# The second attention in eight blocks of four heads and one query tile

### What is the reference?

```python
def _L0_attn_b_ref(x, W_q, W_k, W_v, W_o, W_down_kv, W_up_k, W_up_v):
    ...
    latent_kv = (k + v) @ W_down_kv
    k_rec = (latent_kv @ W_up_k).reshape(b, s, H, HD).transpose(0, 2, 1, 3)   # 16 heads of 8
    v_rec = (latent_kv @ W_up_v).reshape(b, s, H, HD).transpose(0, 2, 1, 3)
    scores = jnp.einsum('bhqd,bhkd->bhqk', qh, k_rec) / math.sqrt(d)
    decay = jnp.exp(-LAMBDA_DECAY * jnp.abs(t[:, None] - t[None, :]))
    scores = scores * decay[None, None, :, :]
    attn = jax.nn.softmax(scores, axis=-1)
    out = jnp.einsum('bhqk,bhkd->bhqd', attn, v_rec)
```

### What was edited?

The second attention no longer goes through `attention_phase` with `DecayedScores` but through a function of its own, `decayed_attention`. Its unit is a block: four heads and one of the two query tiles. A block has 8 S units, 9 exps of 512 columns, its own maxima (4 rows in place of 8), its own accumulator bank (two in turn) and its own division. ST and PV matmuls are 128 columns wide. `AHEAD` is 8 in place of 13, and a block's S units and MT are put in at the latest right before its first ST.

```diff
--- before.py
+++ after.py
@@ -174,8 +174,8 @@
                     norm_phase(nc, phase("norm3", norm, "norm1"), x_tok, KT, w, xnT, bank)
                 project_second(nc, phase("project2", scope, "project1"), w, xnT, v_group, q_flat, q_stack, keys, bank)
             with ExitStack() as scope:
-                attention_phase(nc, phase("attention2", scope, "attention1"), DecayedScores(w, q_stack, k_stack), w, v_group,
-                                attn_tok, bank, keys=keys)
+                decayed_attention(nc, phase("attention2", scope, "attention1"), w, q_stack, k_stack, v_group, attn_tok, bank,
+                                  keys)
             xh, xl = (lb(s, [P, OWN * P], F16) for s in ("xh2", "xl2"))
             score = lb("score2", [P, OWN, E], F32)
             with ExitStack() as scope:
...
+def decayed_attention(nc, ph, w, q_stack, k_stack, v_group, attn_tok, bank, keys):
+    ident = w["ident"]
+    scale = C ** -0.5 / QS ** 2
+    blocks = [(g, i) for g in range(NG) for i in range(OWN)]
+    NB = len(blocks)
+    S_BANKS, ST_BANKS, O_BANK = 3, 3, 6
+    LAG, AHEAD, RATE = 2, 8, 1.2
+    PROBS = LAG + 2
+    STACKS = HG // PER2
...
+    def pieces(i, part):
+        cut, end = (i + 1) * P, OWN * P
+        if part:
+            return [(BANK, T, 0)]
+        return [(0, cut, 0)] + ([(T + cut, T + end, cut)] if cut < end else []) + [(end, BANK, end)]
+    units = [(h, part) for h in range(HG) for part in range(2)]
+    def segments(i):
+        return [(i, i), (KT + i, i), (KT + 1, 1) if i == 0 else (0, 0)] + [(j, j) for j in range(OWN, KT)]
+    steps = []
+    for b, (g, i) in enumerate(blocks):
+        some = segments(i)
+        steps += [(b, 0, [[(h, *some[x], x * P) for x in range(4)] for h in range(HG)]),
+                  (b, 1, [[(h, *some[x], (x - 4) * P) for x in range(4, 8)] for h in range(HG)]),
+                  (b, 2, [[(h, *some[8], h * P) for h in range(HG)]])]
+    PARTS = 3
+    NS = len(steps)
+    exps_before = [0]
+    for _, _, some in steps:
+        exps_before.append(exps_before[-1] + len(some))
+    def selects_before(n):
+        return 2 * -(-n // PARTS)
+    order = [("S", 0, u, 0) for u in range(len(units))] + [("MT", 0, 0, 0)]
+    todo = []
+    for b, (g, i) in enumerate(blocks):
+        if b:
+            if i == 0:
+                todo += [("K", g, j, 0) for j in range(len(keys.jobs(g)))]
+            todo += [("S", b, u, 0) for u in range(len(units))] + [("MT", b, 0, 0)]
+    cost = {"ST": 1, "PV": 2, "ON": 1}
+    span = NB * (9 * cost["ST"] + PARTS * cost["PV"] + cost["ON"]) / RATE
+    done, passed = 0, 0
+    def catch_up(needed=0):
+        nonlocal done
+        upto = max(needed, min(len(todo), int(AHEAD + (len(todo) - AHEAD) * passed / span)))
+        some = todo[done:max(done, upto)]
+        done = max(done, upto)
+        return some
+    for n in range(NS + LAG):
+        items = [("ST", n, i, 0) for i in range(len(steps[n][2]) if n < NS else 0)]
+        if n >= LAG:
+            items[2:2] = [("PV", n - LAG, 0, 0)]
+            if n > LAG and (n - LAG) % PARTS == 0:
+                items.append(("ON", (n - LAG) // PARTS - 1, 0, 0))
+        for item in items:
+            first = item[0] == "ST" and n >= PARTS and n % PARTS == 0
+            order += catch_up(todo.index(("MT", n // PARTS, 0, 0)) + 1 if first else 0)
+            order.append(item)
+            passed += cost[item[0]]
+    order.append(("ON", NB - 1, 0, 0))
...
+                elif kind == "ST":
+                    b, s, some = steps[a]
+                    g, i = blocks[b]
+                    if s == 0 and u == 0:
+                        pe.wait_ge(max_loaded[b], 16 * PER2)
+                    t = exps_before[a] + u
+                    if t >= ST_BANKS:
+                        pe.wait_ge(exp_done, t - ST_BANKS + 1)
+                    dst = bank(S_BANKS + t % ST_BANKS)
+                    for h, j, _, col in some[u]:
+                        last = nc.tensor.matmul(dst[:, col:col + P], k(g, h)[:, j * P:(j + 1) * P],
+                                                q(g, h)[:, i * P:(i + 1) * P], start=True, stop=True)
+                    last.then_inc(st_full, 1)
+                else:
+                    b, s, some = steps[a]
+                    g, i = blocks[b]
+                    if s == 0 and b >= 2:
+                        pe.wait_ge(o_ready, b - 1)
+                    pe.wait_ge(exp_done, exps_before[a + 1])
+                    pe.wait_ge(selected, selects_before(a + 1))
+                    flat = [(col // P if s < 2 else 0, h, jv, x, col) for x, segs in enumerate(some) for h, _, jv, col in segs]
+                    for place, h, jv, x, col in sorted(flat):
+                        last = nc.tensor.matmul(
+                            bank(O_BANK + b % 2)[32 * h:32 * h + 32, 0:P], v_group[:, jv, g, h, :],
+                            prob[:, a % PROBS, x, col:col + P], start=s == 0 and place == 0, stop=s == PARTS - 1,
+                            skip_group_check=True)
+                    last.then_inc(pv_done, 1)
...
+            for n, (b, s, some) in enumerate(steps):
+                if n >= PROBS:
+                    act.wait_ge(pv_done, n - PROBS + 1)
+                for i in range(len(some)):
+                    t = exps_before[n] + i
+                    for item in made_before["ST", n, i, 0]:
+                        take_keys(item)
+                    act.wait_ge(st_full, t + 1)
+                    nc.scalar.activation(prob[:, n % PROBS, i, :], bank(S_BANKS + t % ST_BANKS), ACT.Exp, scale=scale)\
+                        .then_inc(exp_done, 1)
+                if n >= PARTS and n % PARTS == LAG - 1:
+                    copy_out(n // PARTS - 1)
+            copy_out(NB - 1)
...
```

More of the change, by code:

```diff
@@ L783, in banks @@
                 [seg(1, 0, 0), seg(3, 0, 384)], [seg(2, 0, 0), seg(6, 1, 256)], [seg(5, 1, 0), seg(7, 1, 384)]]
[L786 to L832, removed]
 def attention_phase(nc, ph, scores, w, v_group, attn_tok, bank, later=None, aside=None, keys=None):
@@ L1255, in _, with q, k, slot_bank @@
                         split((n - 3) // 2)
+def decayed_attention(nc, ph, w, q_stack, k_stack, v_group, attn_tok, bank, keys):
[7 more added lines that the diff above has]
+    STACKS = HG // PER2
+    prob = ph.sb("prob", [P, PROBS, HG, BANK], F32)
+    o_sum = ph.sb("o_sum", [P, 2, P], F32)
+    half_max = ph.sb("half_max", [P, PER2, STACKS, 2], F32)
+    row_max = ph.sb("row_max", [P, HG], F32)
+    max_neg = ph.sb("max_neg", [HG, NB, P], F16)
+    inverse = ph.sb("inverse", [P, NB, HG], F32)
+    junk = ph.sb("junk", [P, S_BANKS + ST_BANKS, BANK], BF16)
+    key_taken = ph.sb("k_high_of_low_rows", [P, keys.TAKEN, BANK], F16)
+    (slot_full, slot_free, st_full, exp_done, pv_done, o_ready, max_ready, inverse_ready, selected, key_taken_ready) = ph.sem(
+        "slot_full", "slot_free", "st_full", "exp_done", "pv_done", "o_ready", "max_ready", "inverse_ready", "selected",
+        "key_taken_ready")
+    max_loaded = [ph.sem(f"max_loaded{b}") for b in range(NB)]
+    def q(g, h):
+        return q_stack[:, g * STACKS + h // PER2, h % PER2, :]
+    def k(g, h):
+        return k_stack[:, g * STACKS + h // PER2, :]
+    def pieces(i, part):
[47 more added lines that the diff above has]
+    order.append(("ON", NB - 1, 0, 0))
+    slots = [item for item in order if item[0] in ("S", "K", "MT", "ON")]
+    number = {item: n for n, item in enumerate(slots)}
+    making = [item for item in order if item[0] == "K"]
+    last_made = {g: [item for item in making if item[1] == g][-1] for g in range(1, NG)}
+    made_before, behind = {}, []
+    for item in order:
+        if item[0] == "K":
+            behind.append(item)
+        elif item[0] == "ST":
+            made_before[item], behind = behind, []
+    NU = len(units)
+    def slot_bank(n):
+        return bank(n % (S_BANKS + ST_BANKS) if n < NU else n % S_BANKS)
+    def slots_before(n):
+        return n - (S_BANKS + ST_BANKS) + 1 if n < NU else max(NU, n - S_BANKS + 1)
+    with nc.Block() as block:
+        @block.sync
+        def _(sp):
+            for b, (g, i) in enumerate(blocks):
+                sp.wait_ge(slot_free, number["MT", b, 0, 0] + 1)
+                for x in range(PER2):
+                    row = PITCH2 * x + ROWS2
+                    sp.dma_start(q_stack[row:row + 1, g * STACKS:(g + 1) * STACKS, x, i * P:(i + 1) * P],
+                                 max_neg[x * STACKS:(x + 1) * STACKS, b, :]).then_inc(max_loaded[b], 16)
+        @block.tensor
+        def _(pe):
+            for kind, a, u, _ in order:
+                if kind in ("S", "K", "MT", "ON"):
+                    n = number[kind, a, u, 0]
+                    at = slot_bank(n)
+                    if slots_before(n) > 0:
+                        pe.wait_ge(slot_free, slots_before(n))
+                if kind == "K":
+                    s, c = keys.jobs(a)[u]
```

(87 more changed lines are left out.)

### What does the profiler show before the change?

One profiled execution on the slowest core, in us unless ns is written; L12 is line 12 of the kernel. 1 busy time (PEld: TensorE's weight loads), 2 busy tenths in 40 slices (PEclk: granted clock), 3 DMA queues, 4 the chain that ended last, 5 costly groups with the idle time before them and its releaser, 6 DMA issues. The chain is left out here.

```text
span 534.9 us, 7984 instructions; the slowest of 8 cores (532.1 to 534.9 us)
## 1 busy us (share of the span) xinstructions
PE 439.7 (82%) x2615; PEld 209.7 (39%) x2615; DVE 343.3 (64%) x945; ACT 305.3 (57%) x562; POOL 200.9 (38%) x242
## 2 busy tenths in 40 slices
PE   1968699999889575999999999958457898865996
PEld 0321133333223362444444444424222544433885
DVE  5499999999400248697566655554787788116664
ACT  2760089999888243446555555535614865854564
POOL 9010016586845110455555555533400110210564
PEclk9976799999999767899999999996975999996898
DMA  5442002222100007100000000000010000000000
GB/s 126 129 108 57 1 1 90 89 90 89 47 0 1 1 1 205 39 1 1 0 2 0 2 0 1 0 2 0 1 39 1 0 2 1 1 2 1 2 1 12
DMA packets 9465, 15.32 MB, mean 29 GB/s; under 512 B 2096, under 2 KB 6576, under 8 KB 9104
## 3 DMA queue, kind: packets, MB, share of 16 engines
q1 hardware_dynamic: 9424, 14.81, 10.2%
HBM read 13.06 MB, written 0.13 MB: 25 GB/s over the span
## 5 line engine op out<-in xcount | busy, mean ns | idle before, releaser
L1085 ACT ACTIVATE prob_attention<-ps 128x512 f32<-128x512 f32 (+1 forms) x224 | 115.0, 593 | 56.6 <-PE ps L1031 56.1
L1585 POOL TENSOR_TENSOR hl_moe<-hidden_moe,hh_moe 128x512 f16<-128x512 f32 (+1 forms) x99 | 98.8, 998 | 100.8 <-ACT hh_moe L1431 99.7
L1431 ACT ACTIVATE hh_moe<-hidden_moe 128x512 f16<-128x512 f32 (+1 forms) x99 | 55.4, 559 | 83.5 <-DVE hidden_moe L1551 81.8
L1551 DVE TENSOR_TENSOR hidden_moe<-ps,gated_moe 128x512 f32<-128x512 f32 (+1 forms) x96 | 57.9, 603 | 62.4 <-DVE gated_moe L1543 48.6
L1006 PE MATMUL ps<-k_stack,q_stack 128*128 128x512 f16 (+3 forms) x304 | 84.1, 358 | 15.0 <-DVE k_stack L1199 3.5
L1031 PE MATMUL ps<-q_stack,k_stack 128*128 128x256 f16 (+3 forms) x352 | 73.1, 302 | 4.0 <-ACT prob_attention L1085 3.2
L1228 POOL TENSOR_SCALAR_AFFINE_SELECT prob_attention<-prob_attention 128x512 f32<-128x512 f32 x48 | 29.5, 635 | 121.9 <-ACT prob_attention L1085 121.9
L1260 PE MATMUL ps<-xl,wh 128*128 128x512 f16 (+1 forms) x198 | 70.9, 358 | 1.9 <-PEq L226 1.7
L1261 PE MATMUL ps<-xh,wl 128*128 128x512 f16 (+1 forms) x198 | 70.8, 358 | 0.0
L1262 PE MATMUL ps<-xh,wh 128*128 128x512 f16 (+1 forms) x198 | 70.5, 356 | 0.0
L1177 DVE TENSOR_REDUCE half_max_attention<-ps 128x1 f32<-128x512 f32 x96 | 62.5, 685 | 1.3 <-PE ps L1006 0.7
(11 more groups left out here) (150 smaller groups left out, 552.8 us busy)
## 6 DMA issues: line engine op xcount, KB each, us to landing
raw_weights_attention<-in_experts SPq DMA_DIRECT2D x11, 576.0 KB, 3.7
w_pick<-in_pick SPq DMA_DIRECT2D x1, 1024.0 KB, 13.8
q_stack<-q_flat SPq DMA_DIRECT2D x16, 64.0 KB, 2.0
w_k_decay<-in_k_decay SPq DMA_DIRECT2D x1, 960.0 KB, 10.3
w_b_wu<-in_b_wu SPq DMA_DIRECT2D x1, 864.0 KB, 6.8
x_first<-in_x SPq DMA_DIRECT2D x2, 256.0 KB, 3.9
x_tok<-in_x_own_order SPq DMA_DIRECT2D x1, 512.0 KB, 15.0
w_b_wq<-in_b_wq SPq DMA_DIRECT2D x1, 512.0 KB, 4.1
```

Source lines behind the costliest of these rows:

```text
L1085: nc.scalar.activation(prob[:, n % PROBS, h, 0:width], bank(S_BANKS + t % ST_BANKS)[:, 0:width], ACT.Exp, scale=scores.scale).then_inc(exp ...
L1431: nc.scalar.activation(hh[:, u % RING, :], hidden[:, u % RING, :], ACT.Copy).then_inc(high_done, 1)
L1551: nc.vector.tensor_tensor(hidden[:, u % RING, :], turn_bank("P", u)[:, 0:width], gated[:, u % RING, :], ALU.mult)\
L1585: nc.gpsimd.tensor_tensor(hl[:, u % RING, :], hidden[:, u % RING, :], hh[:, u % RING, :], ALU.subtract)\
```

### How long did it take before?

| what | value |
|---|---|
| time, median of 3 runs | 536.77 us (536.05 to 537.28) |
| the profiled execution's own time | 536.63 us |
| its span on the slowest core | 534.9 us |
| PE busy | 439.7 us, 82% of the span |
| DVE busy | 343.3 us, 64% |
| ACT busy | 305.3 us, 57% |
| POOL busy | 200.9 us, 38% |
| a copy into the query tile (`q_stack<-q_flat`), issue to landing | 2.0 us |
| granted PE clock, 400 to 405, 405 to 410, 410 to 415, 415 to 420 us | 0.75, 0.50, 0.50, 0.89 |
| granted PE clock, 420 to 480 us | 1.00 |

### Did it help?

The kernel now needs 3.3% more time.

The changed kernel takes 554.27 us (median of 4 runs, 553.8 to 554.59) against 536.41 us for the kernel before. The ratio is 1.0334, 95% interval 1.0321 to 1.0347: slower by 17.9 us, where 530.5 us had been forecast.

The account below looks back on a forecast made before the run. The prediction took VectorE, without slack, and a nearly full PE to bound the second attention. Earlier first exp, some 8 us of joints and a shorter tail end it near 471 us, not 477: 6 us gained, 530.5 us, range 525 to 538.5.

Parts of the forecast that it names:

- An earlier start: Start of the second attention: fewer units ahead of the first exp, which comes at about 403 us, 11 us earlier.
- The work stays: Second attention: work hardly changes; 72 exps of 512 columns for 64 and 16 narrow ones, same 64 score units, 18 key pieces.
- A shorter tail: End of the second attention: the time after the last maxima shrinks from 21 us to about 10.
- Open joints: Between blocks: maxima turned, copied and waited for eight times, not four; uncovered at blocks 4, 6, 7, costing some 8 us.
- The step that failed: Second attention: joints cost some 8 us, so last maxima come at about 461 us and the stage ends near 471.
- VectorE without slack: Second attention: VectorE has about 60 us of work and no slack to take back the time lost at the joints.
- The rival that was named: 128-column matmuls: if weight loads no longer hide, 13 us more PE in transposed scores, 540 us; slower by over 0.2%: 0.22.

### Why was the prediction wrong?

The cause of the slowdown is the order in which the new function puts a block's maxima ahead of the scores that need them, and not the blocks themselves. A block is four heads and one query tile; a turn is the transposition of its row maxima by PE. The new order closes the score units of a block, the turn of its maxima, their negation, the copy into the query tile and the first transposed score up against each other. In the changed kernel PE stood still 8.9 us in five places for the copy and 11.2 us in eight turns for the maxima. With the copy not waited for, and nothing else moved, the kernel took 543.5 us in place of 554.3 us. With the score units moved ahead in the order (the constant RATE, which sets how soon they come, at 1.4 in place of 1.2) it took 543.5 us as well, with no wait for a copy left. With the turns also put off behind two or more items of main work it took 536.7 us, the time of the kernel before (ratio 1.0, 0.9989 to 1.0011). So of 17.9 us some 11 came back with the wait for the copies and 7 with the later turns. Both are more than the stops that went away (8.9 and 5.3 us), and PE's clock had fallen behind such stops. With the copy not waited for, cores with almost the same waits took 80.6 us from the first exp to the last division where the clock fell twice and 77.6 us where it did not. The turns were put off only in the kernel whose score units had been moved ahead, so that the two shares add up in the changed kernel's own order is not shown.

Point by point:

- **An earlier start.** The forecast had the first exp at 403 us in place of 414.3 us. It came at 402.4 us. Right.
- **The work stays.** Forecast: 72 exps, the same score and key units, nearly the same busy times. Measured: ScalarE is busy 305.0 us in place of 305.3 us and VectorE 346.5 us in place of 343.3 us. Right.
- **A shorter tail.** Forecast about 10 us behind the last maxima in place of 21 us. Measured: from 482.7 us to the last division at 495.0 us, 12.4 us. Right in kind and 2 us too short; PE ran at the lower clock there (0.68 from 480 to 490 us).
- **Open joints.** The forecast read from the code that blocks 4, 6 and 7 would have their maxima turned right before their first score, and it priced all the joints at some 8 us. The places were right: ScalarE stood 5.00, 6.33 and 5.01 us ahead of just these blocks. The size was not. Moving the score units ahead, which ended the waits for the copy, gave back 10.7 us (taking away those waits alone 10.8 us). The turns, seven behind the first with 8.5 us of standing in place of three with 2.3 us before, gave back another 6.8 us once they were put off: together 17.5 us. What was missed is that such a stop is paid beyond itself. VectorE runs dry behind PE (3.28 us ahead of block 4), ScalarE behind both, and PE comes back at 1.2 GHz: the products of 1.08 us took 1.94 us.
- **The step that failed** is the price of the joints, 8 us, and with it the last maxima at 461 us. The forecast reached 471 us for the end of the stage as last maxima at 461 us, 5 us later than before, and 10 us of tail; how the 461 us is made up it does not write out. The last maxima came at 482.7 us. Two things were mis-sized. Closing the joints gave back 17.5 us where 8 us stood. And the earlier first exp was trusted to bring the last maxima forward: taking the 8 us out again leaves 453 us for them, 3 us earlier than before, and 463 us for the end. With the joints closed by order alone they came at 463.5 us and the last division at 475.7 us, against 477.1 us before. The earlier start is no gain by itself, for it only moves units from ahead of the first exp to behind it: 41 score and 12 key units were left to do there before, 48 and 18 after. So 11.6 us of earlier first exp ended as 1.4 us on the profiled cores, and as nothing in the time. When the kernel before was made to start its exps 6.0 us earlier by taking 13 units out of the start, its last maxima came 9.1 us later and it took 546 us in place of 536.5 us; PE then also stood 4.9 us for copies that those units had covered, so this prices both together.
- **VectorE without slack.** The forecast gave VectorE about 60 us of work in the stage and no slack. In the kernel before it was busy 53.6 us from 393 to 477 us, and 50.8 of the 62 us from 395 to 457 us, up to its last maxima; PE was busy 68.8 us of the same 84. Neither engine was full. With nothing but the order changed the kernel took between 536.7 and 554.3 us, which points to their waits for each other along the one order.
- **The rival that was named,** narrow matmuls with unhidden weight loads at 540 us, gave the right sign for a wrong reason, and its 540 us is not the 530.5 us plus the 13 us that it named. The kernel before with its matmuls cut to 128 columns took 536.5 us, ratio 1.001 (0.9999 to 1.0021).

On the copy, the Trainium skill bears on the size. "DMA: Bandwidth & Descriptors", section "Anatomy of one DMA — SWDGE (gpsimd) path", fits that path with a fixed cost of about 2.0 us whatever the transfer size, most of it the receipt of the write. The copies here go out from SyncE's queue, but the trace agrees in size: ahead of block 4 the negation ended at 443.85 us and the first score started at 446.06 us, 2.21 us with two copies of 256 numbers each between them.

On the matmuls, "TensorE: Matmul & The Clock Gate" in the Trainium skill, section "Wait — 56ns, not 53.3ns?", has 55.6 ns from start to start at 128 columns at full clock. The trace of the kernel before with narrow matmuls lies 15% above it: 12 of them in 0.77 us, 64 ns each, weight loads and the change to the next group of work included.

What stays open: how much of the 10.8 us is the copy itself and how much the clock behind it, and why score units placed still earlier (RATE 1.9 in place of 1.4) cost 4.6 us, though no copy was waited for there either. For that there is only its tail of 21 us.

### What carries over to other kernels?

- Where engines share one order list, a finer division adds one chain of latencies (reduce, turn, negate, copy) for each new piece. Before the pieces are made smaller, count the items of the order between the turn of each piece and its first use. Here 0 to 4 items left 8.9 us of standing at the copies and 8 or more left none; in another order 7 items left 0.3 us.
- Do not count an earlier start on one engine as time saved until you know that the last pieces of the others come earlier too. Here a first exp 11.6 us earlier came with last maxima 7.5 us later.
- Leave work between the last reduction and the matmul that reads it. Putting off the turns by two or more items of other work was worth 6.8 us.

### What did the runs show of the hardware that was not expected?

- Stops of 2.5 us of PE were followed by stretches at the lower clock, with mean 0.83, 0.83 and 0.68 over the 10 us around them, and the same matmuls took 1.94 us in place of 1.08 us. Shorter stops could come ahead of it too: with the score units moved ahead, PE stood 1.25 us for a key piece and the clock was 0.67 from 450 to 460 us. With the turns also put off the clock was 1.00 from 410 to 470 us on the profiled core, though PE stood 1.46 us there once.
- Cores of one run differed in this with almost the same waits. With the copy not waited for, five cores kept the clock at 1.00 from 405 to 480 us and took 77.6 us from the first exp to the last division, and the three on which it fell took 80.6 us.
- Halving the width of 128 transposed-score matmuls and as many product matmuls, from 256 to 128 columns, cost nothing that can be measured at full clock (ratio 1.001, 0.9999 to 1.0021), although each new one brings its own weight load.
